# A graph network of six layers: group tables written apart from the scatters, a flag broadcast on four partitions, zero rows early, one hat moved to ScalarE

**Profile.** The page is one execution under the profiler, slowest core; times in us unless marked ns, Lnnn a source line. Parts: engine busy times, 40 slices in busy tenths (PEclk is TensorE's granted clock), DMA queues, the critical chain, the costliest instruction groups (busy, mean ns, idle before and its releaser), DMA issues.

```text
span 8322.6 us, 225758 instructions
## 1 busy us (share of the span) xinstructions
PE 6256.0 (75%) x76870; PEld 5311.6 (64%) x76870; DVE 6171.7 (74%) x21668; ACT 2621.9 (32%) x6154; POOL 5424.1 (65%) x5678
## 2 busy tenths in 40 slices
PE   3676656666775884666658999799979999577775
PEld 2566656566664663333337888698868888465664
DVE  8666655555556997777767888688868887699996
ACT  0222212222222331111114555455545555111111
POOL 1777776777772214777766777577757776577775
PEclk9555555655556885666668999899989999677776
DMA  1100020000002211111111111111111111111111
GB/s 56 56 2 2 2 14 25 16 16 16 16 17 55 49 46 49 34 34 34 34 30 27 29 29 29 25 30 29 29 25 28 29 29 26 40 32 32 32 32 31
DMA packets 500187, 242.60 MB, mean 29 GB/s; under 512 B 303195, under 2 KB 482309, under 8 KB 497140
## 3 DMA queue, kind: packets, MB, share of 16 engines
q0 software_dynamic: 181056, 98.01, 8.1%
q1 hardware_dynamic: 319064, 143.79, 7.4%
HBM read 170.60 MB, written 70.68 MB: 29 GB/s over the span
## 4 chain that ended last, share of the span: by engine, by line
POOL 26%; PE 23%; DVE 21%; issue 21%; DMA 5%; DVEq 2%; ACT 1%; SPq 1%; POOLq 0%; ACTq 0%
PE bank L1636 15%; POOL rows L641 10%; POOL d_sorted L616 8%; POOL d_slots L616 7%; DVE comb L1263 4%; DMA d_sorted<-row_st,pos_st 3%; PE bank L1514 2%; DVE comb L1287 2%; DVE conv L1103 2%; DVE window L1304 2%; DVE conv L1054 2%; PE bank L1614 1%; POOL comb L651 1%; DVE comb L1012 1%; PE bank L1626 1%
## 5 line engine op out<-in xcount | busy, mean ns | idle before, releaser
L641 POOL DMA_INDIRECT rows<-d_tab,idx_st x3567 | 3398.5, 953 | 1448.7 <-issue 1014.5
L1817 ACT ACTIVATE conv<-bank 128x512 f32<-128x512 f32 x1476 | 1395.5, 1102 | 732.8 <-PE bank L1614 731.0
L1636 PE MATMUL bank<-comb 128*128 128x160 bf16 x16740 | 1235.3, 234 | 102.2 <-DVE comb L1287 69.6
L1636 PEld LDWEIGHTS bank<-comb 128*128 128x128 bf16 x16740 | 1161.9, 98 | 151.8 <-DVE comb L1287 102.3
L616 POOL DMA_INDIRECT d_sorted<-row_st,pos_st x984 | 943.7, 959 | 339.6 <-issue 305.1
L616 POOL DMA_INDIRECT d_slots<-pay_st,pos_st x784 | 757.9, 967 | 250.6 <-issue 249.1
L1445 PE MATMUL bank<-conv 128*128 128x25 f32 x3536 | 851.0, 366 | 0.0
L1445 PEld LDWEIGHTS bank<-conv 128*128 128x128 f32 x3536 | 812.3, 299 | 0.0
L1263 DVE TENSOR_SCALAR comb<-comb,colid 128x384 bf16<-128x384 f16 x1860 | 509.5, 337 | 376.9 <-PE bank L1636 370.6
L1614 PE MATMUL bank<-fill,conv 32*128 32x64 f32 x23616 | 742.9, 273 | 0.0
L1514 PE MATMUL bank<-ident,conv 128*128 128x128 f32 x3936 | 709.2, 356 | 27.2 <-DVE conv L1103 27.2
(11 more groups left out here) (323 smaller groups left out, 11468.4 us busy)
## 6 DMA issues: line engine op xcount, KB each, us to landing
rows<-d_tab,idx_st POOLq DMA_INDIRECT x3567
comb<-d_lo SPq DMA_DIRECT2D x372, 96.0 KB
d_sorted<-comb SPq DMA_DIRECT2D x16, 1107.0 KB
rows<-d_sorted SPq DMA_DIRECT2D x123, 144.0 KB, 2.2
d_blk<-conv SPq DMA_DIRECT2D x246, 66.0 KB
d_sorted<-row_st,pos_st POOLq DMA_INDIRECT x984, 2.1
d_slots<-pay_st,pos_st POOLq DMA_INDIRECT x784, 2.1
comb<-d_lo_a SPq DMA_DIRECT2D x248, 32.0 KB
```

The source lines that it names most:

```text
L641: pool.indirect_dma_start(out=rows[b][:, r * f:(r + 1) * f], out_offset=None, in_=D[f"tab{l}"], in_offset=bass.IndirectOffsetOnAxis(ap=idx ...
L1636: last = mm(spread_x[:, j, :, :], oh[:, k, j * P:(j + 1) * P], xparts[:, part, :, :].rearrange("p (a k) f -> p k a f", k=LO)[:, k, :, :], ...
L1817: last = cp(view[:, i, :, :, :], bank[4 + i][:, :].rearrange("p (j b k) -> p j b k", j=R, k=16), ACT.Copy)
```

**Timings so far.**

| what | value |
|---|---|
| median of 3 runs | 8320.11 us (8316.4 to 8320.66) |
| profiled execution | 8324.37 us, span 8322.6 us |
| PE busy | 6256.0 us (75%) |
| VectorE (DVE) busy | 6171.7 us (74%) |
| GpSimd (POOL) busy | 5424.1 us (65%) |
| ScalarE (ACT) busy | 2621.9 us (32%) |
| L616, scatter of 128 rows by GpSimd (`d_sorted`, 984 of them) | 959 ns each, 1.26 us from one to the next |
| L1725, ScalarE copy of 128x1024 | 1023 ns |
| chain that ended last | POOL 26%, PE 23%, DVE 21%, issue 21%, DMA 5% |

**Reference program.**

```python
h = relu(layernorm(x));  x = x + L0_attention(h)       # scores by src, messages from dst
h = relu(layernorm(x));  x = x + L1_attention(h)       # q[dst] . k[src], softmax over dst
h = relu(layernorm(x))
# spline convolution, three times
v = edge_attr * 3; lo = floor(v); f = v - lo           # degree 1, 4 knots in each of 3 directions
msg = sum_s basis[:, s] * (x @ W[wi[:, s]])[src]
agg = segment_sum(msg, dst) / clip(count(dst), 1) + x @ R + b
h = relu(layernorm(x));  x = x + L3_attention(h)
# every segment_max and segment_sum runs over the edges of one node
```

**Change tried.** The flags of the first sort are loaded early, and VectorE makes the first group tables right after the first sort's last positions (`prepare_groups`), ahead of the slots. SyncE writes and reloads them before it waits for the scatters. The group table of the second sort is also written and loaded before the wait for that sort's scatters, and only on four partitions; the reload of the slots is issued there too. The zero rows at the ends of the node tables are written at the start, all at once. ScalarE computes the hat around knot 1 as relu(1 - abs(a - 1)), which VectorE computed before.

```diff
@@ SyncE, start
+            for l in range(LAYERS):
+                sp.dma_start(D[f"tab{l}"][NT * P:, :], zero[0:(P if l == 0 else 1), 0:TABF[l]]).then_inc(s_fillr, 16)
+            for l in QF:
+                sp.dma_start(D[f"q{l}"][NT * P:, :], zero[:, 0:QF[l]]).then_inc(s_fillr, 16)
...
-            sp.wait_ge(s_fillr, 16 * (1024 // FILLROWS))
-            for u in range(2):
-                sp.wait_ge(s_sc[u], (SORTS // 2) * EB * 16)
+            sp.wait_ge(s_fillr, 16 * rests)
             sp.wait_ge(s_flag, NT * 16)
+            sp.dma_start(flg[:, :], D["flags0"].rearrange("(g p) a -> g (p a)", p=P)).then_inc(s_slots, 16)
 
             def load_groups():
 
-                sp.dma_start(flg[:, :], D["flags0"].rearrange("(g p) a -> g (p a)", p=P)).then_inc(s_slots, 16)
+                for u in range(2):
+                    sp.wait_ge(s_sc[u], (SORTS // 2) * EB * 16)
                 sp.dma_start(comb[:, 0:G * R * 4].rearrange("p (g c) -> p g c", g=G),
                              D["slots0"][0:NB * R, :].rearrange("(g p r) a -> p g (r a)", p=P, r=R)).then_inc(s_slots, 16)
@@ tables(l)
-                rest_of = D[f"tab{l}"][NT * P:, :]
-                sp.dma_start(rest_of, zero[0:(P if l == 0 else 1), 0:f]).then_inc(s_tabw, 16)
...
-                    sp.dma_start(D[f"q{l}"][NT * P:, :], zero[:, 0:q]).then_inc(s_tabw, 16)
@@ SyncE, order of the work
+            share_groups()
             load_groups()
             tables(0)
-            share_groups()
             source_rows()
             sp.wait_ge(s_flag, 2 * NT * 16)
             sp.dma_start(flg[:, :], D["flags1"].rearrange("(g p) a -> g (p a)", p=P)).then_inc(s_slots, 16)
+            sp.wait_ge(s_same, 3)
+            sp.dma_start(D["same1"].rearrange("(g p) -> g p", p=P), same_g[:, :]).then_inc(s_samew, 16)
+            sp.wait_ge(s_samew, 64)
+            sp.dma_start(same[0:H, :], D["same1"].rearrange("(a n) -> a n", a=1).to_broadcast([H, NB])).then_inc(s_samer, 16)
+            sp.wait_ge(s_E, G)
+            sp.dma_start(fill_all[0:G, :], D["slots0"][0:NB * R, :].rearrange("(g c) a -> g (c a)", g=G)).then_inc(s_slots, 16)
             for u in range(2):
                 sp.wait_ge(s_sc[u], (SORTS // 2 + per(u)) * EB * 16)
-            sp.wait_ge(s_same, 3)
-            sp.dma_start(D["same1"].rearrange("(g p) -> g p", p=P), same_g[:, :]).then_inc(s_samew, 16)
-            sp.wait_ge(s_E, G)
-            sp.dma_start(fill_all[0:G, :], D["slots0"][0:NB * R, :].rearrange("(g c) a -> g (c a)", g=G)).then_inc(s_slots, 16)
-            sp.wait_ge(s_samew, 64)
-            load_same(1)
             blocks_out(0)
@@ VectorE, preparation
-            def prepare():
-
-                dve.wait_ge(s_slots, 32)
+            def prepare_groups():
+
+                dve.wait_ge(s_slots, 16)
                 c(v.tensor_tensor_scan(cum[:, :], ones[0:G, :], flg[:, :], 0.0, ALU.mult, ALU.add))
...
                 v.tensor_scalar(first_i[:, :], cum[:, 0:1], bank[3][0:G, 0:1], -1.0, ALU.add, ALU.add).then_inc(s_nid, 1)
+                dve.wait_ge(s_nid, 1)
+
+            def prepare():
+
+                dve.wait_ge(s_slots, 32)
@@ VectorE, conv_slots
-                for kk in (1, 2):
+                for kk in (2,):
...
-                dve.wait_ge(s_hats, 2)
+                dve.wait_ge(s_hats, 4)
@@ VectorE, order of the work
             sort(0)
+            prepare_groups()
             starts(1)
@@ TensorE, order of the work
             pe.wait_ge(s_rank, EB * SORTS)
+            prepare(0)
             starts(1)
             h_transposed(0)
             node_tables(0)
-            prepare(0)
@@ ScalarE, conv_slots
                 cp(hats[:, :, :, 3], src, ACT.Relu, bias=less2[:, 0:1]).then_inc(s_hats, 1)
+                far = fill_all[:, 0:3 * G * R]
+                cp(far, wide[:, 0:3 * G * R], ACT.Abs, bias=less1[:, 0:1]).then_inc(s_hats, 1)
+                act.wait_ge(s_hats, 3)
+                cp(hats[:, :, :, 1], far.rearrange("p (d s) -> p s d", d=3), ACT.Relu, bias=ones[:, 0:1], scale=-1.0).then_inc(s_hats, 1)
```

More of the change, by code:

```diff
@@ L192, in build @@
         less2 = sb("less2", [P, 1])
+        less1 = sb("less1", [P, 1])
         idx_a = sb("idx_a", [P, G + RING, R], I32)
@@ L315, in build @@
         WAYS = {0: 2 * H, 1: 3 * F, 5: H * F}
-        tabw = {l: sum(64 if m in ATT else 32 for m in range(l + 1)) for l in range(LAYERS)}
+        tabw = {l: sum(32 if m in ATT else 16 for m in range(l + 1)) for l in range(LAYERS)}
+        rests = 1024 // FILLROWS + LAYERS + len(QF)
         def per(u):
@@ L621, in _ @@
                 else:
-                    pool.wait_ge(s_fillr, 16 * (1024 // FILLROWS))
+                    pool.wait_ge(s_fillr, 16 * rests)
                     quads(pool, lambda g, u, b, o: scatter(g, u, b))
@@ L671, in _ @@
             c.add(v.memset(less2[:, :], -2.0))
+            c.add(v.memset(less1[:, :], -1.0))
             c.add(v.memset(less_big[:, :], -BIG))
```

**Forecast.** The prediction took the kernel as serial at two table hand-overs, before the second sort and before attention. Its sum was 8320 - 21 - 31 + 2 - 1 = 8269 us, range 8256 to 8286.

**Outcome.** Run time stayed within half a per cent, down by 0.46%.

The changed kernel takes 8281.47 us (median of 5 runs, 8276.0 to 8288.22) against 8320.66 us of the kernel before in the same comparison: a ratio of 0.9954, 95% interval 0.9939 to 0.9968. It is 39.2 us faster. The profiled execution has a span of 8278.9 us, 43.7 us less than the one of before; the difference of the medians is the better number.

A forecast was written before the change was run, and what follows sets the result against it.

The forecast's parts named there:

- the two places of the gain: The serial gaps before the second sort and before the first attention stage; outside them nothing large is touched.
- First hand-over: Between the sorts: VectorE's 20.84 us wait for the local numbers' broadcast goes; second sort starts about 21 us earlier.
- VectorE would start right after its preparation: Before the second sort: broadcast lands before the slots (near 1231), some 8 us of preparation remain, then VectorE starts.
- Second hand-over: Between second sort and attention: start moves from 2566.9 to near 2535, so 31 us gained.
- the flag table would drop out: Before attention: on four partitions, issued before the last scatters, the flags' broadcast no longer ends the wait.
- What is left after the last scatter: Before attention: last scatter (issued 2526.6) landing and first fetch of sorted rows, giving a start near 2535.
- the 2 MB slot reload: Before attention: the first fetch of sorted rows is perhaps behind this reload, which may take 19 us.
- what lands last: Kernel before, ahead of attention: the 128-partition flag broadcast lands at 2566.9 after 55.8 us of idle VectorE.
- Hats: Attribute hats: VectorE loses three triples of about 3 us but waits for ScalarE until 3185.4 against 3183.4; costs 2 us.
- The rest: Later layers: zero rows written early save about 1 us.
- The strongest way to the other side: Attention and convolution loops, 5700 us: lower granted TensorE clock, 1% gives 8326 us; slower overall given 0.02.

**Why the prediction was right, and which of its terms were off.**

The forecast was 8269 us in a range of 8256 to 8286 us; measured were 8281.47 us. The direction, the two places of the gain and the range held. The forecast gain of 51 us was larger than the measured 39.2 us.

**The main cause of the outcome: two hand-overs in which the next stage waits for transfers became shorter, by 13.8 us (between the two sorts) and 24.3 us (between the second sort and attention of layer 0), together 38.1 us of the 39.2 us.** With the second one put back, attention of layer 0 started 40.87 us after the last scatter instead of 16.41 us, and the ratio to the kernel before went from 0.9954 to 0.9985. With the first sort's group tables written after the node table again, the second sort started at 1259.82 us instead of 1248.01 us and the ratio went to 0.9971. As forecast, GpSimd's scatters carried the first gain to the end of the second sort (the last scatter shifted by 13.9 us).

**First hand-over, forecast 21 us, measured 13.8 us.** The step that failed was that VectorE would start right after its preparation once the broadcast was out of the way. The next wait in line was put at nothing. The second sort also waits for layer 0's query table, 50 KB written in small pieces, issued at 1229.53 us and landed only at about 1248 us; VectorE waited 6.58 us for it. In the kernel before, that landing was hidden under the 20.84 us of the broadcast. With the query table taken out of what the sort waits for, the sort started straight after the preparation, at 1240.40 us; in six kernels that still waited for it, the changed one among them, it started between 1243.4 and 1248.1 us. So 13.8 us is the figure of one trace, at the low end: against the same trace of before, the others would give up to 18.4 us. A further 1.8 us went because the slots arrived at 1233.16 us instead of 1231.36 us: their load was issued 3.4 us later than before, for a reason that stays open.

**Second hand-over, forecast 31 us, measured 24.3 us.** That the flag table would drop out was right. What is left after the last scatter was forecast as some 8 us and took 16.41 us. The term that was mis-sized was the 2 MB slot reload, which the forecast priced at 19 us like the load of the same bytes between the sorts. It runs on few DMA engines: alone it shows a DMA share (packet time over 16 engines' time) of 0.19 and 79 GB/s, so 2 MB need some 25 us. It held up two things in turn. The fetch of the first rows was issued only 7.87 us after the last scatter, when the scatters had landed, and then took 8.5 us to land. With the reload cut into 120 and 3 partitions at the same place, these two fell to 2.16 us and 2.5 us, the DMA share rose to 0.91, and the kernel took 8269.63 us against 8323.76 us before, a ratio of 0.9937. With the reload moved to the end of attention, attention also started 4.65 us after the last scatter, but 17.1 us of waiting appeared at the block stores there, and nothing was won.

By the Trainium skill, "DMA: Bandwidth & Descriptors", section "Why a DMA increments its semaphore by 16 and not by 1", 123 partitions are served by 3 engines and 120 by 15. Of sixteen that would be shares of 0.19 and 0.94; 0.19 and 0.91 in these runs agree.

**Why the second hand-over was slow before.** The forecast named the flag table as what lands last. In the trace of the kernel before the first rows landed 0.4 us after it, 36.1 us after they were asked for: both had been asked for behind the reload. When the transfers are asked for counted more than the size of the table. With the table on all 128 partitions, but table and reload asked for before the scatters end, it was 20.15 us from last scatter to attention; with four partitions, but both asked for after the scatters and the table behind the reload, 33.10 us; wide and late, as in the kernel before, 40.87 us. So four partitions alone brought 7.8 us, and the earlier time the other 16.7 us. In the case of the 33.10 us the rows landed 0.3 us after the table, so these 16.7 us needed the reload to be out of the way of the rows; the table's place ahead of it was not enough.

**Hats, forecast 2 us lost, measured 1.2 us lost.** From the start of the second clip of the edge attributes to the product behind the hats 19.70 us passed before and 20.90 us after. VectorE gave up nine instructions, three groups of about 3 us, and then waited 10.20 us for ScalarE, whose absolute value took 2.71 us and whose extra hat took 5.49 us. The forecast had put them at about 3 us and 5.6 us; its own terms, 3176.5 + 3 + 5.6, give 3185.1 us and not the 3185.4 us that it names, a slip of 0.3 us. By the traces this part of the change costs time; no run has it alone. The Trainium skill, "ScalarE: Activation LUTs", section "Table sets: the hidden batching unit", says that relu and abs are in every table set. The trace agrees: between the hats (relu) and the absolute value, from 3126.86 to 3145.93 us, stands no table load.

**The rest, forecast 1 us.** From the product behind the hats to the end the profiled executions differ by 6.3 us, but runs of one kernel differ by 10 to 12 us among themselves, so no cause is claimed for it. The share of the zero rows was not measured by itself.

**The strongest way to the other side**, a lower granted clock of TensorE in the later loops, did not come: from 3200 to 8260 us the granted clock is 0.84 in both traces, between its two levels of 1.2 and 2.4 GHz.

**What to carry to other kernels.**

When a wait for several things is shortened, the gain ends at the next one in line: list what the engine waits for besides, and when each of them lands, before pricing the first. A small transfer can cost what stands ahead of it (28.6 us for 62 KB here), so ask for small tables before a large load, not behind it, and ask what else will queue behind that load. And look at the DMA share while a large load runs alone: at a fifth, cut the partition count so that it spreads (here 120 and 3 instead of 123), which brought the start of attention 11.8 us closer to the last scatter and the whole time some 14 us down with no byte less.

**What the runs showed of the hardware.**

- A 2 MB load into 123 partitions ran at 79 GB/s and a DMA share of 0.19; as 120 and 3 partitions it showed 196 GB/s and 0.91, beside the scatters.
- The first fetch of rows (144 KB) landed 36.1 us after its issue behind that load and a 2 MB flag table, 28.5 us behind that load and a 62 KB one, 8.5 us when the load had been issued 23.1 us before it, and 2.5 us when the load was out of the way.
- A 62 KB load issued 1.8 us behind that 2 MB load took 28.6 us to land (2514.36 to 2542.9 us); issued ahead of it, it had landed 4.2 us after its issue (2497.09 to 2501.3 us).
- Moving such a load to another place moved its harm with it: 11.8 us less between the last scatter and attention (16.41 to 4.65 us), 17.1 us of idle VectorE at the end of attention.
- A 50 KB table written in small pieces landed 18.4 us after its issue, beside the node table's write and GpSimd's flag writes.
